# Shifted loads with three buffers for three of five, issued a chunk sooner, stores of the next tile moved, and a dense stack on two partition halves

**Trace summary.** The page is one execution under the profiler, slowest core; times in us unless marked ns, Lnnn a source line. Parts: engine busy times, 40 slices in busy tenths (PEclk is TensorE's granted clock), DMA queues, the critical chain, the costliest instruction groups (busy, mean ns, idle before and its releaser), DMA issues.

```text
span 815.0 us, 15464 instructions
## 1 busy us (share of the span) xinstructions
PE 703.0 (86%) x5856; PEld 580.5 (71%) x5856; DVE 563.8 (69%) x548; ACT 424.8 (52%) x561; POOL 545.9 (67%) x500
## 2 busy tenths in 40 slices
PE   1105879798998999899988999997999989999987
PEld 1103658677786878688776878786887868788877
DVE  5617767585868777686949778685959678768810
ACT  0023464464747375465746474654746465756541
POOL 6777777777778777777777777777777777200000
PEclk9998789899899999899999999999999999999999
DMA  5857677777768687777768677787778686767300
GB/s 137 233 100 136 119 174 121 146 137 148 141 126 165 116 178 127 143 141 156 136 123 167 117 172 125 174 133 144 141 135 157 109 176 109 168 121 195 74 1 2
DMA packets 228552, 110.53 MB, mean 136 GB/s; under 512 B 176923, under 2 KB 186259, under 8 KB 228269
## 3 DMA queue, kind: packets, MB, share of 16 engines
q1 hardware_dynamic: 211854, 101.83, 52.8%
q0 software_dynamic: 15872, 4.09, 14.4%
q10 hardware_dynamic: 752, 3.62, 1.2%
HBM read 96.19 MB, written 13.28 MB: 134 GB/s over the span
## 4 chain that ended last, share of the span: by engine, by line
DMA 30%; PE 29%; DVE 16%; issue 13%; SPq 7%; POOL 4%; ACT 1%; DVEq 1%; ACTq 0%
DMA sh<-shifted 28%; DVE pairs_lo L590 10%; PE pt L302 8%; SPq L182 5%; DVE raws L583 4%; PE ph L290 4%; POOL rows L251 4%; PE ph L291 3%; PE ph L292 3%; PE pq L281 2%; PE ph L296 2%; PE pt L269 1%; SPq L157 1%; PE pt L318 1%; DVE pairs L583 1%
## 5 line engine op out<-in xcount | busy, mean ns | idle before, releaser
L251 POOL DMA_INDIRECT rows<-tbl,idx x496 | 545.7, 1100 | 153.3 <-issue 124.4
L583 DVE TENSOR_TENSOR raws<-pa,sh 117x1024 f32<-117x1024 f32 x128 | 156.5, 1223 | 179.9 <-DMA sh<-shifted 174.4
L290 PE MATMUL ph<-pairs_hi,w_hi 117*128 117x512 f32 x384 | 194.7, 507 | 80.7 <-DVE pairs_lo L590 80.4
L395 ACT ACTIVATE pairs_hi<-raws 117x1024 fp32r<-117x1024 f32 x192 | 196.6, 1050 | 84.6 <-DVE raws L583 84.4
L590 DVE TENSOR_TENSOR pairs_lo<-raws,pairs_hi 117x1024 fp32r<-117x1024 f32 x192 | 233.5, 1217 | 9.2 <-ACT pairs_hi L395 8.0
L290 PEld LDWEIGHTS ph<-pairs_hi,w_hi 117*128 117x128 f32 x384 | 75.4, 196 | 126.6 <-issue 56.5
L291 PE MATMUL ph<-pairs_hi,w_lo 117*128 117x512 f32 x384 | 155.7, 406 | 0.0
L292 PE MATMUL ph<-pairs_lo,w_hi 117*128 117x512 f32 x384 | 155.5, 405 | 0.0
L302 PEld LDWEIGHTS pt<-g_sb,w 128*128 128x128 f32 x1248 | 143.1, 193 | 3.5 <-issue 2.3
L302 PE MATMUL pt<-g_sb,w 128*128 128x128 f32 x1248 | 143.4, 277 | 2.0 <-ACT g_sb L395 2.0
L395 ACT ACTIVATE g_sb<-pq 128x1280 f32<-128x1280 f32 x64 | 79.4, 1241 | 35.7 <-PE pq L281 34.1
(11 more groups left out here) (47 smaller groups left out, 479.3 us busy)
## 6 DMA issues: line engine op xcount, KB each, us to landing
sh<-shifted SPq DMA_DIRECT2D x320, 234.0 KB
rows<-tbl,idx POOLq DMA_INDIRECT x496
shifted<-rows SPq DMA_DIRECT2D x64, 80.0 KB
fieldwise<-turned SPq DMA_DIRECT2D x16, 312.0 KB
xd<-fieldwise SPq DMA_DIRECT2D x128, 39.0 KB
blk<-blocks SPq DMA_DIRECT2D x16, 250.0 KB
w<-w1t ACTq DMA_DIRECT2D x1, 2496.0 KB, 9.9
wt_sb<-wt ACTq DMA_DIRECT2D x2, 512.0 KB, 11.3
```

What stands on the lines that cost most here:

```text
L251: pool.indirect_dma_start(rows[:, p, f, :], None, tables[f][:, :], bass.IndirectOffsetOnAxis(ap=idx[:, t, f:f + 1], axis=0)).then_inc(done ...
L290: nc.tensor.matmul(o, w0_hi[:, n, :], hi, start=start, stop=False)
L395: return nc.scalar.activation(o, i, ACT.Copy)
L583: nc.vector.tensor_tensor(o, x, sh[:, k % 2, loads[0]:loads[-1] + 1:step, :], ALU.mult).then_inc(s_pairs, 1)
```

**Starting point.**

| | before |
|---|---|
| time, median of 3 | 817.0 us |
| profiled execution's own time | 816.74 us |
| its span | 815.0 us |
| TensorE busy | 703.0 us (86%), 5856 matmuls |
| VectorE busy | 563.8 us (69%) |
| ScalarE busy | 424.8 us (52%) |
| GpSimd busy | 545.9 us (67%) |
| queue 1 (SyncE's transfers) | 101.83 MB, 52.8% of 16 engines |

**Reference program.**

```python
def reference(...):
    e = stack([tbl_f[ids[:, f]] for f in range(39)], axis=1)      # 2048 x 39 x 16
    h, outs = e, []
    for W in (W0, W1):                                            # 128 x (39*39), 128 x (39*128)
        Wr = W[:, :, 0].reshape(128, 39, h.shape[1])
        h = einsum('bfd,bqd,hfq->bhd', e, h, Wr)
        outs.append(h)
    z = sum(concatenate(outs, axis=1), axis=2)                    # 2048 x 256
    h = concatenate([z, dense_ctx], axis=1)
    h = maximum(h @ W_top1 + b_top1, 0)                           # 272 -> 512
    h = maximum(h @ W_top2 + b_top2, 0)                           # 512 -> 256
    return h @ W_top3                                             # 2048 x 1
```

**Change tried.** Loads 0, 2 and 3 get three buffers (`sh3`), loads 1 and 4 keep two (`sh2`). From the third tile on, SyncE issues loads 0, 2, 3 of chunk k+1 ahead of loads 1, 4 of chunk k; in the first two tiles it issues them at the end of chunk k's part. The next tile's stores move: from the third tile on batches 0 and 1 follow the loads of the second chunk and batches 2 and 3 and the looked-up rows those of the third; in the first two tiles batch 0 goes in the third chunk and the rest in the fourth. To make room, the dense features with their weights, three stacked copies, lie on partitions 0 to 50 for the first eight tiles and 64 to 114 for the others, and the output row `y` lies in `u2`, so that the second MLP layer waits for the last output transfer.

```diff
-KS = 2 * 32 + DK
+KS = 3 * DK
+HALVES = 2
+HP = P // HALVES
+TH = TILES // HALVES
+DC = TH * P
+DEEP = (0, 2, 3)
+PLAIN = (1, 4)
-STORE_AFTER = ((), (0,), (1,), (2, 3))
+STORE_EARLY = ((), (0, 1), (2, 3), ())
 STORE_LATE = ((), (), (0,), (1, 2, 3))
...
-        sh = sb("sh", [R, 2, NL, NB])
+        sh3 = sb("sh3", [R, 3, len(DEEP), NB])
+        sh2 = sb("sh2", [R, 2, len(PLAIN), NB])
...
-        ds = sb("ds", [KS, B], f32r)
-        wds = sb("wds", [KS, M1 * P], f32r)
+        ds = sb("ds", [P, DC], f32r)
+        wds = sb("wds", [P, M1 * P], f32r)
...
+        def shifted(k, loads):
+            deep = loads[0] in DEEP
+            i = [(DEEP if deep else PLAIN).index(n) for n in loads]
+            return (sh3[:, k % 3, i[0]:i[-1] + 1, :] if deep else sh2[:, k % 2, i[0]:i[-1] + 1, :])
+
+        def arrived(k, n):
+            d = len(s_sh[n])
+            return s_sh[n][k % d], 16 * (k // d) + 16
...
-                if k >= 2 and n == 0:
-                    sp.wait_ge(s_a, k - 1)
-                if k >= 2 and n:
-                    sp.wait_ge(s_pairs, PAIR_OPS * (k - 2) + USES[n - 1])
+                depth = len(s_sh[n])
+                if k >= depth and n == 0:
+                    sp.wait_ge(s_a, k - depth + 1)
+                if k >= depth and n:
+                    sp.wait_ge(s_pairs, PAIR_OPS * (k - depth) + USES[n - 1])
...
-            load_shifted(0, 0)
+            for n in DEEP:
+                load_shifted(0, n)
             for t in range(TILES):
+                early = t >= 2
                 for c in range(BPT):
                     k = BPT * t + c
-                    for n in (2, 3, 1, 4):
+                    if early:
+                        for n in DEEP:
+                            load_shifted(k + 1, n)
+                    for n in PLAIN:
                         load_shifted(k, n)
                     if c == BPT - 1 and t + 3 < TILES:
                         load_blocks(t + 3)
                     if t + 1 < TILES:
-                        for e in (STORE_LATE if t == 1 else STORE_AFTER)[c]:
+                        for e in (STORE_EARLY if early else STORE_LATE)[c]:
                             store_gathered(t + 1, e)
-                        if c == BPT - 1:
+                        if c == (BPT - 2 if early else BPT - 1):
                             store_picked(t + 1)
-                    load_shifted(k + 1, 0)
+                    if not early:
+                        for n in DEEP:
+                            load_shifted(k + 1, n)
...
-                        nc.tensor.matmul(o, wds[:, w], ds[:, t * P:(t + 1) * P], start=False, stop=False)
+                        nc.tensor.matmul(o, wds[q:q + KS, w], ds[q:q + KS, c:c + P], start=False, stop=False)
...
+                    if t:
+                        act.wait_ge(s_out[(t - 1) % 2], 16 * ((t - 1) // 2 + 1))
...
-                    if t >= 2:
-                        act.wait_ge(s_out[t % 2], 16 * (t // 2))
-                    last = copy(y[:, t % 2, :], pt[0:1, 0:P])
+                    last = copy(y, pt[0:1, 0:P])
```

More of the change, by code:

```diff
@@ L100, in build @@
         u2 = sb("u2", [P, M2, P])
-        y = sb("y", [1, 2, P])
+        y = u2[0:1, 0, :]
         OI, OM, OA = 0, P, P + QB
         OR = OA + 1
-        cst = sb("cst", [P, OR + NR])
+        OD, OW = OR + NR, OR + NR + 1
+        cst = sb("cst", [P, OW + 1])
         ident = cst[:, OI:OI + P]
         own = cst[:, OM:OM + QB]
-        w0x = sh[:, 0, :, :].rearrange("r a b -> r (a b)")[:, 0:2 * J * H].rearrange("r (u j h) -> r u j h", u=2, j=J)
-        w0s = sh[:, 1, 0:2, :].rearrange("r a b -> r (a b)")[:, 0:NS * H].rearrange("r (j h) -> r j h", j=NS)
+        w0x = sh3.rearrange("r s a b -> r (s a b)")[:, 0:2 * J * H].rearrange("r (u j h) -> r u j h", u=2, j=J)
+        w0s = sh2[:, 0, :, :].rearrange("r a b -> r (a b)")[:, 0:NS * H].rearrange("r (j h) -> r j h", j=NS)
         small_t = raws[0:TILES, 0:2, :].rearrange("t a b -> t (a b)").bitcast(i32)
@@ L115, in build @@
         tres = g_sb[0:NA, 28:36, :]
-        raw = g_sb[0:KS, 0:(B + M1 * P) // P, :].rearrange("k a b -> k (a b)")
+        raw = g_sb[:, 0:(DC + M1 * P) // P, :].rearrange("k a b -> k (a b)")
         pa = pb("pa", [P, NPA, NB])
@@ L131, in build @@
         s_wr = sem("s_wr")
-        s_sh = [[sem(f"s_sh{b}_{n}") for n in range(NL)] for b in range(2)]
+        s_sh = [[sem(f"s_sh{n}_{b}") for b in range(3 if n in DEEP else 2)] for n in range(NL)]
         s_a = sem("s_a")
@@ L175, in load_shifted @@
                     sp.wait_ge(s_wr, WR * (t + 1))
-                if k >= 2 and n == 0:
-                    sp.wait_ge(s_a, k - 1)
-                if k >= 2 and n:
-                    sp.wait_ge(s_pairs, PAIR_OPS * (k - 2) + USES[n - 1])
+                depth = len(s_sh[n])
[3 more added lines that the diff above has]
+                    sp.wait_ge(s_pairs, PAIR_OPS * (k - depth) + USES[n - 1])
                 b, q = LOADS[n]
                 src = bass.AP(scratch.tensor, (t % 2 * SROWS + b) * P * D + c * NB, [[P * D, F], [q * P * D, SH], [1, NB]])
-                sp.dma_start(sh[:, k % 2, n, :], src).then_inc(s_sh[k % 2][n], 16)
+                sp.dma_start(shifted(k, (n,)).rearrange("r a b -> r (a b)"), src).then_inc(arrived(k, n)[0], 16)
             def store_fields(t):
@@ L308, in mlp @@
                     pe.wait_ge(s_z2c, t + 1)
+                    q, c = HP * (t // TH), t % TH * P
                     for m in range(M1):
@@ L399, in copy_a @@
                     return
-                act.wait_ge(s_sh[k % 2][0], 16 * (k // 2) + 16)
+                act.wait_ge(*arrived(k, 0))
                 if k >= NPA:
                     act.wait_ge(s_pairs, PAIR_OPS * (k - NPA) + 2)
-                copy(pa[0:R, k % NPA, :], sh[:, k % 2, 0, :]).then_inc(s_a, 1)
+                copy(pa[0:R, k % NPA, :], shifted(k, (0,)).rearrange("r a b -> r (a b)")).then_inc(s_a, 1)
             def turn(t):
@@ L465, in mlp_out @@
                     act.wait_ge(s_act, 3 * t + 3)
-                    act.dma_start(out[t * P:(t + 1) * P, :].rearrange("b a -> a b"), y[:, t % 2, :]).then_inc(s_out[t % 2], 16)
+                    act.dma_start(out[t * P:(t + 1) * P, :].rearrange("b a -> a b"), y).then_inc(s_out[t % 2], 16)
             def top_out(k):
@@ L569, in pair @@
                 for n in loads if v == 0 else [v] + loads:
-                    dve.wait_ge(s_sh[k % 2][n], 16 * (k // 2) + 16)
+                    dve.wait_ge(*arrived(k, n))
                 if e in SPLIT_OP:
@@ L580, in pair @@
                         dve.wait_ge(s_main, J * (k - 2) + FULL[n0 + len(loads) - 1] + 1)
-                x = (sh[:, k % 2, v, :] if v else pa[0:R, k % NPA, :]).unsqueeze(1).to_broadcast([R, len(loads), NB])
-                step = loads[-1] - loads[0] if len(loads) > 1 else 1
-                nc.vector.tensor_tensor(o, x, sh[:, k % 2, loads[0]:loads[-1] + 1:step, :], ALU.mult).then_inc(s_pairs, 1)
+                x = shifted(k, (v,)) if v else pa[0:R, k % NPA, :].unsqueeze(1)
+                nc.vector.tensor_tensor(o, x.to_broadcast([R, len(loads), NB]), shifted(k, loads), ALU.mult).then_inc(s_pairs, 1)
             def low(k, e):
@@ L655, in _ @@
             dve.wait_ge(s_dense, 16)
-            nc.vector.tensor_copy(ds[:, :], raw[:, 0:B]).then_inc(s_setup, 1)
-            nc.vector.tensor_copy(wds[:, :], raw[:, B:]).then_inc(s_setup, 1)
+            nc.vector.tensor_copy(ds[:, :], raw[:, 0:DC]).then_inc(s_setup, 1)
+            nc.vector.tensor_copy(wds[:, :], raw[:, DC:]).then_inc(s_setup, 1)
             dve.wait_ge(s_setup, 18)
[L659 to L662, removed]
+            nc.vector.scalar_tensor_tensor(ds[:, :], ds[:, :].bitcast(f32), cst[:, OD:OD + 1], raw[:, 0:DC], ALU.mult, ALU.add
+                                           ).then_inc(s_setup, 1)
+            nc.vector.scalar_tensor_tensor(wds[:, :], wds[:, :].bitcast(f32), cst[:, OW:OW + 1], raw[:, DC:], ALU.mult, ALU.add
+                                           ).then_inc(s_setup, 1)
             for k in range(CHUNKS):
@@ L672, in constants @@
     import numpy as np
-    steps = np.zeros((P, 1 + NR), np.float32)
+    steps = np.zeros((P, 3 + NR), np.float32)
     steps[:, 0] = np.arange(P)
-    steps[:, 1:] = np.arange(NR)
+    steps[:, 1:1 + NR] = np.arange(NR)
+    for o in range(0, P, HP):
+        steps[o + 2 * DK:o + 3 * DK, 1 + NR] = -1.0
+        steps[o + DK:o + 2 * DK, 2 + NR] = -1.0
     own = np.zeros((P, QB), np.float32)
@@ L706 @@
     ids = x["ids"].reshape(TILES, BPT, QR, C4, QB, F).transpose(0, 1, 3, 2, 4, 5).reshape(TILES, P, F)[:, :, order]
-    dense = np.zeros((KS, B + M1 * P), np.float32)
-    for o in range(0, KS, 32):
-        dense[o:o + D, 0:B] = x["dense_ctx"].T
-        dense[o + D, 0:B] = 1.0
-        dense[o:o + D, B:] = x["W_top1"][2 * H:]
-        dense[o + D, B:] = x["b_top1"]
+    dense = np.zeros((P, DC + M1 * P), np.float32)
+    for g in range(HALVES):
+        for o in range(HP * g, HP * g + KS, DK):
```

(4 more changed lines are left out.)

**Outcome.** The edit saved 1.7% of the run time.

The changed kernel takes 806.55 us, the median of 10 runs (799.43 to 819.9), against 817.33 us of the kernel before (10 runs, 814.46 to 824.59). The ratio is 0.9828 with an interval of 0.9782 to 0.9873; it leaves disturbed runs out, so it is a little lower than the quotient of the medians. The change is faster, and its interval is clear of 1; but the medians differ by 10.8 us where 35 us were forecast, and the time lies above the range. The profiled execution took 797.14 us and is one of the faster ones.

What follows compares the result with a forecast made beforehand. The prediction took VectorE's waits for shifted loads (37.4 us reaching TensorE) to bound the kernel. Three quarters of them (28 us) plus 7 us for clock and the first two tiles gave 817 - 35 = 782 us, range 765 to 802.

Steps and rivals of the forecast that it cites:

- VectorE's waits for shifted loads bound the kernel before: Shifted loads feeding VectorE: it waits 146.4 us in 56 waits, up to 9.0 us, of which 37.4 us reach TensorE.
- The change puts the stores behind chunks 1 and 2, so that the field loads cover their landing: SyncE's queue at the tile's edge: loads no longer wait for landed stores, so VectorE's first product never waits for a fresh transfer.
- I estimate that they land 2 to 4 us late: Fourth chunk's loads 1 and 4, behind four stores (6.74 us) and eight field loads (4.64 us); TensorE's lag hides most.
- A fed tile takes about 42.0 us: TensorE's 366 matmuls a tile: 42.0 us fed, 47.5 us starved, 44.8 us average; 14 changed tiles would save 39 us.
- The dense stack only shortens setup beside the first gathers, nearly nothing: Dense features and weights stacked anew: only setup beside the first gathers gets shorter, worth nearly nothing.
- The clock term: TensorE's clock no longer drops: up to 15 us more; 7 us counted for clock and the first two tiles together.
- The rival: Two shallow loads come 3 us later in every chunk, TensorE starves more often, about 825 us; chance 0.06 slower.

**Why the direction was right and the size wrong.**

**The main cause.** The prediction looked at VectorE, TensorE and SyncE and left out GpSimd, whose gathers take as long for a tile as TensorE does once it is fed: 43 us against 42.8 us. The change does take the starving away, but the gathered rows then come too late. With five of the 31 gathered fields left out from the third tile on, the kernel before still took 817.44 us and the changed one 783.53 us, so without that limit the change is worth 34 us. With all gathers the changed kernel took 806.55 us: the gathers keep back 23 us.

**That 34 us is so near the 35 us forecast is luck.** A second loss, which was not foreseen either, is still in it: with the dense matmul on all 128 partitions instead of 51, and the five fields left out, the time was 763.25 us, 54 us below the kernel before. The forecast put 39 us on fed tiles and up to 15 us on the clock, and then counted 35 of these 54 without a row that gave the share; so its sum was too small for the starving taken away, and it lacked both losses. The two losses do not add up in the kernel as it was changed: with all gathers, the dense matmul on 128 partitions gained nothing (810.97 us).

**That VectorE's waits for shifted loads bound the kernel before: right.** They went from 146.4 to 63.7 us (100 to 750 us of the two traces), TensorE's share of the chain that ended last from 29% to 69%, and the kernel before with fewer gathers gained nothing.

**"The change puts the stores behind chunks 1 and 2, so that the field loads cover their landing": right for the landing, wrong in what it leaves out.** This is the step that failed. SyncE's waits for landed stores between 144 and 700 us, 37.5 us before, are gone. But GpSimd does not occur in the prediction's sum. It issues its 496 gathers back to back, from 2.89 to 693.22 us, 1.39 us each or 43 us for 31. In the kernel before, SyncE had no wait for gathers in that stretch; in the changed one it waits 152.6 us for them, and everything behind the stores in its one queue waits too. Three buffers for three loads with the stores left late, and the dense matmul at full height, took 791.02 us, inside the range forecast although all fields were gathered; the same kernel with the stores moved 810.97 us. With the stores left late SyncE still waited 125.4 us for gathers, but VectorE at most 3.6 us at a time for a shifted load, against 10.4 us with them moved. Without the third buffers the same move gained: the kernel before with only the stores moved took 802.41 us. A part that helps alone and hurts beside another cannot be priced from the kernel before alone.

**"I estimate that they land 2 to 4 us late" (loads 1 and 4, those with two buffers, of a tile's fourth chunk): the term was too small.** The queue times ahead of these loads were no larger than assumed: four stores took 4.85 us (6.74 assumed) and eight field loads 4.33 us (4.64). The wait of 5.66 us ahead of the stores, until the gathers had landed, was missing, and VectorE waited 8.84 us. TensorE's lag hid all but 3.22 us of it, but its clock then fell: from 238 to 250 us the granted clock was 0.51, the 1.2 GHz level, and that tile took 52.4 us instead of 42.8. Of these 9.6 us, 3.22 are the wait, and about 6 (an estimate: half of the 12 us) the clock. In the profiled execution all waits of TensorE for VectorE lie before 240 us. SyncE's waits for gathers go on behind that, 101.4 us from 276 to 672 us, with TensorE solid, so only some of them cost time.

**"A fed tile takes about 42.0 us": near, but not by its working.** It came from counting matmuls in one 44 us window that does not begin and end at a tile, and the windows of the changed kernel's fed stretch hold anything from 371 to 400. Measured from tile to tile, a fed tile takes 41.47 us with the dense matmul at full height and 42.82 us in the changed kernel.

**"The dense stack only shortens setup beside the first gathers, nearly nothing": wrong, a loss of 20 us that shows once the gathers are out of the way.** Only the setup was looked at. A matmul of 51 partitions between matmuls of 128 lengthens each of four column groups from 0.56 to 0.90 us, and the first MLP layer from 2.33 to 3.68 us; with 81 partitions or 128 it does not. In the kernel before this was hidden (816.74 us with the dense stack alone on two partition halves, against 815.23), because TensorE had slack; where TensorE sets the pace it is paid in every tile (783.53 against 763.25 us). From start to start, the full-height matmuls ahead of the short one take 0.32 us instead of 0.14, the short one itself 0.25 instead of 0.15, and those behind it 0.33 instead of 0.27. The Trainium skill, "TensorEngine Tiling (Array Packing)", section "Key Properties", says that a change of tiling mode drains TensorE, and its section "Available Configurations" lists modes of 128, 64 and 32 rows. The traces agree as far as they go: 81 and 128 partitions need the full-height mode, 51 fit the 64-row one, and the loss stands at the borders. That the mode is the reason and not the number of partitions as such was not taken apart.

**The clock term** was an estimate without a row behind its size. The mean granted clock of the profiled executions rose from 0.960 to 0.978, and to 0.985 with the five fields left out.

**The rival** (the two loads with two buffers come late in every chunk, 825 us) did not come in the changed kernel: from 276 to 500 us VectorE waited 1.4 us for shifted loads in all. With the dense matmul at full height such waits were frequent, 123.0 us in 25 waits from 144 to 700 us, and the time was 810.97 us.

**What stays open.** The timed runs of the changed kernel spread over 20 us, those with fewer gathers over 0.2 us. So the gathers make the spread, but the one trace is of an execution of 797.14 us, and which waits the longer ones meet was not seen. Three buffers with late stores were not run with the dense matmul of 51 partitions, nor with fewer gathers, so whether the move of the stores is worth anything beside them when the gathers are no limit is not known. The output row in `u2` was never tried alone.

**What to carry to other kernels.**

Before pricing an earlier use of some data, look up when its producer is done, and read the pace of every engine that works back to back, even one that no wait names: if its period is near the tile's, it is the next limit. A queue issued in order hands one early wait to everything behind it, so put what can wait behind what cannot. When operands are rearranged to save memory, check the partition count of the matmuls they feed: the cost shows only once TensorE sets the pace.

**What the runs showed of the hardware.**

A 51-partition matmul between 128-partition ones costs TensorE 0.34 us more at the full clock than one of 81 or of 128 partitions (0.90 us for the group instead of 0.56). A gather of 128 rows on GpSimd takes 1.25 us from issue to issue at best (0.94 busy and 0.30 between) and 1.39 us on average, with nothing it waits for: 690 us for 496. In the six kernels with all gathers the last one was issued between 693 and 707 us, a spread of 2%, whatever the other engines did.
